# A four-layer graph network on one core: 56 source gathers and an index chain change blocks, and the edge term becomes one product a step, placed by transfers

### What is the reference?

```python
deg_isqrt = maximum(segment_sum(1, dst), 1) ** -0.5
h = relu(layernorm(x))
N_h = segment_sum((h * deg_isqrt)[src] * edge_weight, dst) * deg_isqrt
x = x + leaky_relu((h + N_h) @ W0.T + b0, 0.01)
h = relu(layernorm(x))
# 4 attention layers, with a self loop at every node (its edge attribute is the mean of the incoming ones)
for l in range(4):
    p = h @ W[l];  e = ea @ We[l]
    a = leaky_relu((p @ a_s)[src] + (p @ a_d)[dst] + e @ a_e, 0.2)
    a = segment_softmax(a, dst)
    h = layernorm(segment_sum(p[src] * a, dst) + b[l]) * gamma[l] + beta[l]
return x + h
```

### What does the change do?

The three broadcast attention vectors get a buffer each and are loaded together, and the edge attributes are loaded behind them. The 16 small transfers that fill EB move from the end of the first block's queue to the end of setup's. Setup gathers 44 of the 100 source tiles; the first dense block gathers the other 56 ahead of its 101 target tiles. The edge term is one product with VE as the stationary operand and 500 edges as columns; its 4 x 500 result is copied to one buffer, AES, which a transfer stores to DRAM at its place, and conv_layer loads all of it back at once. The chain behind the setup loop is spread over the first ten slots of the first dense block; the segment sums of each layer's edge term move to slots 2 to 4 of that layer's dense block. The mask stores move into the setup loop's queue program.

```diff
...
+SOON = 44
...
+        term_t = nc.dram_tensor("term_t", [L, E], F32, kind="Internal").ap()
...
-        attb = Yb[:, 1408:1408 + L * D]
+        attb = [Yb[:, 896:896 + L * D], Yb[:, 1408:1408 + L * D], RB[:, 8400:8400 + L * D]]
...
+                sp.wait_ge(s_att, 48)
...
-                sp.wait_ge(s_e4, 1)
-                sp.wait_ge(s_ebz, 1)
-                for a in range(Q):
-                    for j in range(3):
-                        sp.dma_start(EB[j * Q + a:j * Q + a + 1, a * D:(a + 1) * D],
-                                     E4[j + 1:j + 2, :]).then_inc(s_eb, 16)
-                    sp.dma_start(EB[KS - 1:KS, a * D:(a + 1) * D], E4[0:1, :]).then_inc(s_eb, 16)
...
                 for n, att in enumerate((att_s, att_d, att_e)):
-                    if n:
-                        act.wait_ge(s_attf, n)
-                    act.dma_start(attb[:, :], att.rearrange("l f -> (l f)").unsqueeze(0)
+                    act.dma_start(attb[n], att.rearrange("l f -> (l f)").unsqueeze(0)
                                   .broadcast_to([D, L * D])).then_inc(s_att, 16)
                 act.wait_ge(s_att, 48)
...
+                dve.wait_ge(s_att, 48)
                 for n, (w, o) in enumerate(((WR, SD[:, :, 0]), (WR, SD[:, :, 1]), (WER, VE[:, :]))):
-                    dve.wait_ge(s_att, 16 * (n + 1))
+                    at = attb[n].rearrange("p (l f) -> p l f", l=L)
                     nc.vector.tensor_tensor(PR, w, at, ALU.mult).then_inc(s_attf, 1)
...
-        AES = R[:, 6300:6300 + C * L].rearrange("p (c l) -> p c l", l=L)
+        TGTB = [R[:, c0:c0 + Q * P] for c0 in (9900, 10400, 7100, 7600)]
+        AES = AL[0:L, :, :].rearrange("l a e -> l (a e)")
...
-                gather_x(pool, S, srcI, 0, C, s_xsrc)
+                gather_x(pool, S, srcI, 0, SOON, s_xsrc)
...
                     dve.wait_ge(s_aep, g + 1)
-                    nc.vector.tensor_copy(AES[:, g * Q:(g + 1) * Q, :],
-                                          PT[2 + g % 2][0:P, 0:Q * L].rearrange("p (a l) -> p a l", a=Q)).then_inc(s_aes, 1)
+                    if g:
+                        dve.wait_ge(s_aet, 16 * g)
+                    nc.vector.tensor_copy(AES, PT[2 + g % 2][0:L, 0:Q * P]).then_inc(s_aes, 1)
...
-                dve.wait_ge(s_sgn, EG)
-                dve.wait_ge(s_cnt, EG)
-                ch.link(nc.vector.tensor_scalar(NLT, SGN, -0.5, 0.5 * P, ALU.mult, ALU.add))
-                ch.link(nc.vector.tensor_tensor(DEG, NLE, NLT, ALU.subtract))
-                ch.add(nc.vector.tensor_scalar(HIT, DEG, 0.5, None, ALU.is_ge))
-                ch.link(nc.vector.tensor_scalar(NLT, NLT, 0.5, None, ALU.is_le))
-                ch.link(nc.vector.tensor_tensor(NLT, NLT, HIT, ALU.mult))
-                ch.link(nc.vector.tensor_tensor(NLT, NLT, SEL3[:, :, 1], ALU.mult))
-                ch.link(nc.vector.tensor_tensor(S1, SEL3[:, :, 2], DEG, ALU.subtract))
-                ch.link(nc.vector.tensor_tensor(S1, S1, NLT, ALU.mult))
-                ch.link(nc.vector.tensor_tensor(DEG, DEG, S1, ALU.add))
-                nc.vector.tensor_scalar(DEG, DEG, 1.0, None, ALU.max).then_inc(s_sdeg, 1)
-                ch.link(nc.vector.tensor_scalar(NLE, NLE, -1.0, float(TC), ALU.add, ALU.mult))
-                ch.link(nc.vector.tensor_tensor(NLE, NLE, SEL3[:, :, 0], ALU.add))
-                ch.link(nc.vector.tensor_scalar(SGN, SEL3[:, :, 0], float(TC), float(C), ALU.mult, ALU.add))
-                ch.link(nc.vector.tensor_tensor(SGN, SGN, NLE, ALU.subtract))
-                ch.link(nc.vector.tensor_tensor(SGN, SGN, NLT, ALU.mult))
-                ch.link(nc.vector.tensor_tensor(NLE, NLE, SGN, ALU.add))
-                ch.link(nc.vector.tensor_scalar(NLE, NLE, -float(NOWHERE), None, ALU.add))
-                ch.link(nc.vector.tensor_tensor(NLE, NLE, HIT, ALU.mult))
-                ch.link(nc.vector.tensor_scalar(NLE, NLE, float(NOWHERE), None, ALU.add))
-                ch.link(nc.vector.tensor_copy(rowI[:, :], NLE))
-                dve.wait_ge(s_sroot, 1)
-                ch.link(nc.vector.reciprocal(HIT, ROOT))
-                ch.link(nc.vector.tensor_tensor(alphaS[:, :], WIS[:, :], HIT, ALU.mult))
-                dve.wait_ge(s_bc, 3)
-                ch.link(nc.vector.tensor_copy(BB[:, :, :], banks[5][0:P, 0:(L - 1) * W]
-                                              .rearrange("p (l f) -> p l f", l=L - 1)))
-                dve.wait_ge(s_aet, 1)
-                for l in range(L):
-                    ch.link(nc.vector.tensor_scalar(AE[:, l, :], banks[6][0:C, l * P:(l + 1) * P], KL[:, l:l + 1],
-                                                    None, ALU.add))
-                for l in range(L):
-                    seg.total(lg[:, :], AE[:, l, :])
-                    ch.link(nc.vector.tensor_tensor(AL[:, l, :], lg[:, :], mx[:, :], ALU.mult))
...
-                    for a in range(Q):
-                        ins = nc.tensor.matmul(PT[2 + g % 2][0:P, a * L:(a + 1) * L],
-                                               XT[:, g % 2, a * P:(a + 1) * P], VE[:, :], start=True, stop=True,
-                                               skip_group_check=True)
-                    ins.then_inc(s_aep, 1)
+                    nc.tensor.matmul(PT[2 + g % 2][0:L, 0:Q * P], VE[:, :], XT[:, g % 2, :], start=True,
+                                     stop=True).then_inc(s_aep, 1)
...
-                pe.wait_ge(s_aes, EG)
-                for l in range(L):
-                    ins = nc.tensor.transpose(banks[6][0:C, l * P:(l + 1) * P], AES[:, :, l], ident[0:P, 0:P])
-                ins.then_inc(s_aet, 1)
-                carries(pe, seg, [(2 + l, ("total", lg[:, :])) for l in range(L)])
...
+                def keep_masks(k):
+                    sp.wait_ge(s_mask, (k + 1) * EG // 5)
+                    c0, c1 = k * C // 5, (k + 1) * C // 5
+                    dma2(sp, m_v[:, c0:c1, :], M[:, c0:c1, :], s_mst)
+
+                def place_edge_term(g):
+                    sp.wait_ge(s_aes, g + 1)
+                    sp.dma_start(term_t[:, g * Q * P:(g + 1) * Q * P], AES).then_inc(s_aet, 16)
+
                 for g in range(EG):
+                    if g >= 7:
+                        place_edge_term(g - 7)
                     if g >= 3:
                         sp.wait_ge(s_ge, g - 2)
                     sp.dma_start(SRCB[g % 3], src_v[g * Q * P:(g + 1) * Q * P].unsqueeze(0)
@@ -833,12 +799,22 @@
                         sp.wait_ge(s_mask, g - 3)
                     dma2(sp, TGTB[g % 4], dst_v[g * Q * P:(g + 1) * Q * P].unsqueeze(0).broadcast_to([P, Q * P]),
                          dst_rows[g % 4].s)
-                for k in range(5):
-                    sp.wait_ge(s_mask, (k + 1) * EG // 5)
-                    c0, c1 = k * C // 5, (k + 1) * C // 5
-                    dma2(sp, m_v[:, c0:c1, :], M[:, c0:c1, :], s_mst)
+                    if g > 5 and g % 5 == 3:
+                        keep_masks(g // 5 - 1)
+                for g in range(EG - 7, EG - 3):
+                    place_edge_term(g)
+                keep_masks(4)
+                for g in range(EG - 3, EG):
+                    place_edge_term(g)
+                sp.wait_ge(s_e4, 1)
+                sp.wait_ge(s_ebz, 1)
+                for a in range(Q):
+                    for j in range(3):
+                        sp.dma_start(EB[j * Q + a:j * Q + a + 1, a * D:(a + 1) * D],
+                                     E4[j + 1:j + 2, :]).then_inc(s_eb, 16)
+                    sp.dma_start(EB[KS - 1:KS, a * D:(a + 1) * D], E4[0:1, :]).then_inc(s_eb, 16)
                 sp.wait_ge(s_eb, 16 * 4 * Q)
-                sp.wait_ge(s_br, 48)
+                sp.wait_ge(s_aet, 16 * EG)
                 sp.wait_ge(s_mst, 160)
...
-                        if early and t == groups + 4:
+                        if early and t == groups + 3:
...
         def first_moves(pool, a, b):
-            gather_x(pool, T, dstI, a, b, s_xdst)
-
-        dense(0, SHARES[0], TC, first_moves, [(s_xsrc, 16 * C), (s_xdst, 16 * TC)])
+            rest = C - SOON
+            gather_x(pool, S, srcI, SOON + min(a, rest), SOON + min(b, rest), s_xsrc)
+            gather_x(pool, T, dstI, max(a, rest) - rest, max(b, rest) - rest, s_xdst)
+
+        class Sources:
+
+
+            def pe(self, pe, k):
+                pass
+
+            def act(self, act, k):
+                if k + SHARES[0] == 7:
+                    act.wait_ge(s_sdeg, 1)
+                    nc.scalar.activation(ROOT, DEG, ACT.Sqrt).then_inc(s_sroot, 1)
...
+                t = k + SHARES[0]
+                if t == 0:
+                    self.ch = Chain(dve, "segment_chain")
+                ch = self.ch
+                if 0 < t <= 10:
+                    ch.wait()
+                if t == 0:
+                    ch.link(nc.vector.tensor_scalar(NLT, SGN, -0.5, 0.5 * P, ALU.mult, ALU.add))
+                    ch.add(nc.vector.tensor_tensor(DEG, NLE, NLT, ALU.subtract))
+                elif t == 1:
```

(152 more changed lines are left out.)

### What does the profiler show before the change?

The page is one execution under the profiler, slowest core; times in us unless marked ns, Lnnn a source line. Parts: engine busy times, 40 slices in busy tenths (PEclk is TensorE's granted clock), DMA queues, the critical chain, the costliest instruction groups (busy, mean ns, idle before and its releaser), DMA issues. The chain is left out here.

```text
span 2120.6 us, 40351 instructions
## 1 busy us (share of the span) xinstructions
PE 1589.2 (75%) x9195; PEld 1197.2 (56%) x9195; DVE 1627.9 (77%) x8491; ACT 1548.2 (73%) x7842; POOL 1059.3 (50%) x919
## 2 busy tenths in 40 slices
PE   2595188888768886887597885796884996884882
PEld 1594155555457775554596553794552994543762
DVE  3565289999879996798687897786896786986762
ACT  0363199999869995798497995697993996992541
POOL 0477778700035553877102786005774007772777
PEclk9999999999979997799697997897996997995885
DMA  8454323321122112221324121323113123213331
GB/s 154 109 146 115 96 52 101 94 60 57 37 82 70 56 56 77 51 60 44 89 64 113 25 55 48 93 67 91 44 44 95 51 65 80 54 44 107 92 82 35
DMA packets 133766, 156.76 MB, mean 74 GB/s; under 512 B 58204, under 2 KB 91269, under 8 KB 133527
## 3 DMA queue, kind: packets, MB, share of 16 engines
q1 hardware_dynamic: 76935, 127.96, 21.4%
q0 software_dynamic: 56160, 25.44, 5.8%
q10 hardware_dynamic: 432, 0.79, 0.1%
HBM read 106.05 MB, written 68.16 MB: 82 GB/s over the span
## 5 line engine op out<-in xcount | busy, mean ns | idle before, releaser
L220 POOL DMA_INDIRECT S<-row_t,rowI x400 | 540.6, 1352 | 559.4 <-DMA row_t<-T 419.1
L962 PE MATMUL bank<-AC,XT 128*125 128x390 f32 x800 | 325.9, 513 | 0.4
L1031 ACT ACTIVATE R<-bank 125x128 f32<-125x128 f32 x1200 | 321.1, 302 | 0.0
L1031 ACT ACTIVATION_READ_ACCUMULATOR R<-bank 125x1 f32 x1200 | 275.2, 237 | 0.0
L208 PE MATMUL bank<-ident,Y 125*128 125x125 f32 x800 | 130.3, 288 | 150.7 <-ACT Y L982 73.9
L208 PEld LDWEIGHTS bank<-ident,Y 125*128 125x128 f32 x800 | 97.2, 149 | 248.5 <-issue 139.6
L1075 DVE BATCH_NORM_STATS2 st<-R 125x6 f32<-125x128 f32 x800 | 173.6, 281 | 67.3 <-issue 66.8
L1820 PE MATMUL bank<-WCX,XT 128*125 128x130 f32 (+1 forms) x1400 | 223.7, 284 | 0.1
L1820 PEld LDWEIGHTS bank<-WCX,XT 128*125 128x125 f32 x1400 | 186.5, 192 | 7.7 <-issue 2.2
L220 POOL DMA_INDIRECT S<-in_x,srcI x100 | 133.1, 1331 | 107.6 <-issue 107.6
L1799 PE MATMUL bank<-R,S 125*128 125x125 f32 x800 | 165.1, 289 | 17.4 <-DVE T L1962 15.0
(11 more groups left out here) (448 smaller groups left out, 4856.0 us busy)
## 6 DMA issues: line engine op xcount, KB each, us to landing
row_t<-T SPq DMA_DIRECT2D x40, 573.1 KB
R<-in_x SPq DMA_DIRECT2D x100, 224.0 KB
out_rows<-R SPq DMA_DIRECT2D x100, 224.0 KB
R<-m_t SPq DMA_DIRECT2D x25, 546.9 KB
S<-row_t,rowI POOLq DMA_INDIRECT x400
T<-in_edge_attr SPq DMA_DIRECT2D x5, 1120.0 KB
x_t<-XB SPq DMA_DIRECT2D x50, 112.0 KB
R<-x_t SPq DMA_DIRECT2D x25, 224.0 KB
```

Source lines behind the costliest of these rows:

```text
L220: pool.indirect_dma_start(to, None, table, bass.IndirectOffsetOnAxis(ap=idx, axis=0), bounds_check=rows - 1, oob_is_err=False).then_inc(do ...
L962: nc.tensor.matmul(LAYERS[a][0:P, 0:3 * D + 6], h0(g, a), ACB[:, 0:3 * D + 6], start=True, stop=True).then_inc(layers_done.s, 1)
L1031: ins = nc.scalar.activation(JUNK[:, a * 3 + l, :], LAYERS[a][0:P, l * D:(l + 1) * D], ACT.Square, scale=D ** -0.5, accum_out=NRM[:, g % N ...
```

### What were the times without the change?

| what | value |
|---|---|
| measured time | 2123.66 us median of 3 (2119.12 to 2123.92) |
| profiled execution | 2122.33 us, span 2120.6 us |
| TensorE busy | 1589.2 us (75%) |
| VectorE busy | 1627.9 us (77%) |
| ScalarE busy | 1548.2 us (73%) |
| GpSimd busy | 1059.3 us (50%) |
| granted TensorE clock, mean | 0.896 |

### Faster or slower?

Faster: a run takes 3.8% less time than it did.

| | before | after |
|---|---|---|
| measured time | 2122.01 us median of 4 (2119.12 to 2123.92) | 2041.93 us median of 4 (2038.38 to 2044.88) |
| ratio | | 0.9622, 95% interval 0.9608 to 0.9635 |
| profiled span | 2120.6 us | 2042.8 us |

The account below looks back on a forecast made before the run. GpSimd's gathers held setup before; afterwards TensorE's setup loop was to bind. An earlier dense block saves 77 us, 9 us are given back, giving 2056 us, with 2036 to 2080 eight times in ten.

Parts of the forecast that it names:

- front: Weights block: attention rows loaded together take about 17 us off, moved EB issues about 10; setup starts near 48 us.
- the loop: Setup loop: TensorE binds at 0.212 us an instruction, wide products 1.32 us a step; 25 steps about 97 us, to 153.
- the stretch up to the dense block: Weights block and setup: the dense block starts near 170 instead of 248 us, 77 us saved.
- the price given back: Dense blocks' busy slots and tails: index chain about 6.5 us, four scans about 2 us each; counted together as 9 us.
- The gathers bind no more: Setup on GpSimd: the 44 gathers end near 120 us and no longer hold setup.
- The end of setup: Behind the loop: last copy and store about 5 us, exposed EB issues with landing about 12; dense block near 170 us.
- The other side: Single AES buffer adds over 3 us to every step, longer dense slots do the rest: 2135 us; slower 0.03.

### Why was the prediction right in its number and wrong about the loop?

The main cause first. Of 80 us gained, 69.5 hang on the 56 source gathers that left setup for the first dense block: with all 100 back in setup, and everything else as changed, the kernel took 2111.40 us against 2041.93. Before, setup lasted until its last gather, while the other engines had been idle for over 40 us. Once the gathers are out of the way, a shorter front (24.3 us) and the loop count in full; with them in the way, front and loop together gained only about 11 us.

The forecast was 2056 us, within 2036 to 2080. It lay 14 us above the measured time: about 6 us because the stretch up to the dense block was put too long, about 4 because the price given back was put too high, and the rest is the difference between the profiled and the timed executions.

- **The front, forecast right.** Setup was to start near 48 us and starts at 48.69 instead of 72.98. Two DMA waits of 8.07 and 8.85 us are gone, about 3 us are lost to the crowded first transfers, and the 10 us that the queue spends on issuing the 16 small EB transfers left this place.
- **The gathers bind no more, right, with the time of their end wrong.** They were to end near 120 us. They took until about 148 us, because many ran slower (below), but stayed off the path: GpSimd idled 17.71 us at the end of setup. The margin was thin: with a second edge-term buffer, and so a shorter loop, the 44 gathers ended setup again.
- **The loop, right in length only.** It was forecast at 97 us for 25 steps, by TensorE's pace of 0.212 us an instruction, taken over from the loop before, with 1.32 us for the wide product. Its end was put at 153 us; the last copy ended at 152.6. The mechanism was another one. TensorE had stood at its lower clock level, 1.2 GHz, for the whole loop before; with the 500-column product it holds the upper one, 2.4 GHz, most of the time, and the eight lookup instructions take 1.04 instead of 1.92 us. With the 4-column products back, TensorE was busy 83.00 of 83 us at a granted clock of 0.50, and the kernel took 2047.78 us; with the wide product added to those, unread, it took 2026.64. TensorE was no longer the bound; what ate the faster pace was the store of the single edge-term buffer, 17.3 us of VectorE's waiting in the loop. With a second buffer the loop's last copy ended 17.9 us earlier and the kernel took 2031.46 us. The two errors, a pace too slow and a wait left out, had opposite signs and nearly cancelled: that the loop's end came out right to half a microsecond was luck.
- **The end of setup, right but for one term.** The issues of the 16 small EB transfers with their landing were put at 12 us behind the last copy; from 153.00 to 164.63 us it is 11.6. Moving them gained nothing: 10 us exposed in front became 10 us exposed at the end. The dense block was to start near 170 us and started at 164.63: the 5 us for the last copy and its store were counted behind a loop that already held them.
- **The price given back, too high.** 9 us were set aside for the index chain, 6.5 us of work, and four segment scans with their carries at 2 us each; these add up to 14.5 us, and the prediction does not say why it counted 9. The first dense block, which took in the chain and the 56 gathers, grew by 1.5 us; without the gathers, but with the chain, it was 0.4 us longer than before. The four later ones, which took in the scans, did not grow: 718.7 us together against 719.3. The step that failed is that work put among busy slots costs most of its duration. The other blocks grew by 4.4 us together. That is less than the 6.5 us by which the four timings of the kernel differ among themselves, and with all gathers back in setup everything behind the first dense block took 1524.5 us, against 1530.8 in the changed kernel and 1527.0 before, with the same code there as in the changed kernel. That speaks against the changed code as its cause.
- **The other side.** The named danger was that the single edge-term buffer adds a round trip of over 3 us to every step. The wait for the store did appear, in 15 of 25 steps and for 3.0 us at most, but in a loop whose TensorE had become faster, and a step is shorter than before, not longer.

The Trainium skill, "TensorE: Matmul & The Clock Gate", Part 1, holds that the throttled state is the default and activity releases it, and advises against idle gaps. The idle 150 to 165 us at 0.50 in the changed kernel agree. Being busy was not enough here, though: the run with the 4-column products had no idle time in 67 to 150 us and stood at 0.50. The measurement decides.

The Trainium skill, "DMA: Bandwidth & Descriptors", Anatomy of one DMA — SWDGE (gpsimd) path, states for a transfer issued by GpSimd a fixed cost of about 2.0 us, most of it the receipt from the memory written. The edge-term stores here carry 8 KB and are issued by SyncE; the 2.9 us from their issue to the start of the next copy are somewhat more than that.

### What carries over to other kernels?

Look for the engine that a block waits for at its end, and move its work to a block where it idles; only then do savings elsewhere in the block count, and they should be sized for the block as it will be, not as it was. Take TensorE's level from the durations of a product that occurs in several stretches (0.65 against 1.08 us here) before a pace is carried over, above all before the trace's first clock record: a column of 1.00 there proves nothing. A single buffer that a store to memory empties can put the round trip into a step; the second one was worth 10.5 us, and would have been worth more if the gathers had not become the last to end. After each gain, look again at which engine ends the block.

### What was not expected of the hardware?

- More work made the kernel faster: one added 500-column product per step, unread, took 21.1 us off, because TensorE kept its upper level with it and fell to the lower without it; what in the product does this, no run tells. Without it TensorE had no idle time from 67 to 150 us and stood at 0.50; with it, none from 56 to 100 us and 1.00. The 0.64 us for which TensorE idled in the ten microseconds ahead of the fall do not explain it: with two edge-term buffers and the wide product it idled 1.8 us from 80 to 90 us and stood at 1.00.
- Gathers are slower in the kernels with the wide product's copy and store. From 58 to 150 us a gather instruction took 1933 ns on average in the changed kernel, up to 3.3 us; with the edge term kept in SBUF, and so without these stores, 1370 ns over the same number of gathers. The pace of TensorE is not the reason: with the unread wide product added, at the upper level, it was 1375 ns. With two edge-term buffers and the stores it was 1987 ns. With all gathers in setup the 100 took from 49.5 to about 235 us, against 74 to 244 before. The lines from the views by line of the changed kernel and of the run with the four products:

```profile
L222 POOL DMA_INDIRECT S<-in_x,srcI x39 | 75.4, 1933 | 15.0 <-issue 15.0
```

```profile
L222 POOL DMA_INDIRECT S<-in_x,srcI x39 | 53.4, 1370 | 17.8 <-issue 17.8
```

The store itself is not likely the reason. Here, in the changed kernel, VectorE idles for 3.00 us until a store has landed, and a gather that lies wholly within that wait takes 1.27 us:

```profile
132.22 1.27 POOL L222 DMA_INDIRECT S<-in_x,srcI  x1 [0.30 <-issue]
...
134.46 0.67 DVE L683 COPY AL<-bank 4x500 f32<-4x500 f32 x1 [3.00 <-DMA term_t<-AL]
```

The gathers of over 2 us in that loop, 16 of them, all ran while VectorE worked almost without a pause: it idled at most 0.46 us during any of them. But a busy VectorE is not enough either: with the unread wide product, and no stores, it worked 61 of 76 us from 58 to 134 us, against 58 in the changed kernel, and no gather took over 2 us. The two kernels also differ in VectorE's copy of the edge term, 4x500 in 0.67 us with the stores and 125x16 in 0.17 us without. No run separates that copy from the store, so the cause is open.
